# A fused decoder layer: attention scores as 32-row array tiles from one query copy, B's broadcast over 128 rows, and a new instruction order on every engine

### Which function is being tuned?

```python
x = layernorm(x + mamba(x))            # selective scan, 256 inner channels, 16 states
x = layernorm(x + cross_attn(x, ctx))  # 16 heads of 8, sequences of 64
x = layernorm(x + moe(x))              # 8 experts, hidden 512, the best 2 of each token

# cross_attn
wq = (q @ wq_w.T + wq_b).reshape(b, t, H, DH)
wk = (k @ wk_w.T + wk_b).reshape(b, t, H, DH)
scores = einsum('bthd,bshd->bhts', wq, wk) / sqrt(DH)
probs = softmax(scores, axis=-1)
# in the scan, for each time step
dBx = dt[..., None] * Bm[:, :, None, :] * x_conv[..., None]
h = dA_t * h + dBx_t
y_t = einsum('ben,bn->be', h, C_t)
```

### Which lines change?

- The queries are copied once, unmasked (`q_copy`, 512 columns); the two query projections of 256 columns become one of 512.
- `scores` takes a tile pair t at once. Each matmul reads only its 32 rows of queries and keys. In a first step the row groups 0 (into one bank) and 2 (into the other) run, then, behind a wait on a new semaphore, groups 1 and 3. The number of score matmuls is the same.
- `broadcast_b` contracts 128 rows in place of 48. The rows of `bc` that were not there before are cleared once in the setup from a zeroed buffer.
- The order of the work is new on SyncE, TensorE, ScalarE, VectorE and GpSimd. On ScalarE, two decay groups no longer stand between the GELUs 24 to 28 and 29 to 31; the rest of the reordering moves single steps by a few places.

```diff
-A_ORDER = ["x2t", "k", "v0", "router", "out", "v1", "x1t", "q0", "sc00", "sc01", "sc10", "sc11", "comb", "q1",
+A_ORDER = ["x2t", "k", "v0", "router", "out", "v1", "x1t", "q", "sc00", "sc01", "sc10", "sc11", "comb",
...
-        select_r = sb("select_r", [48, NSTATE], F32R)
-        qscale = sb("qscale", [P, 8])
+        select_r = sb("select_r", [P, NSTATE], F32R)
+        q_bias = sb("q_bias", [P, 1])
...
-        bc = sb("bc", [48, 2, TOK], F32R)
+        bc = sb("bc", [P, 2, TOK], F32R)
...
-        qm = sb("qm", [P, 4, TOK // 2])
+        qs = sb("qs", [P, TOK])
...
+        score_half = sem("scores_of_even_groups")
...
-                "x1t": (x1t_done, 1, 1), "q0": (q_done, 8, 4), "q1": (q_done, 8, 8),
+                "x1t": (x1t_done, 1, 1), "q": (q_done, 1, 1),
...
-            def scores(it, c, t, u):
-
-                if t == 0 and u == 0:
+            def scores(it, c, t):
+
+
+                if t == 0:
                     pe.wait_ge(k_done, at(c, 4, 4))
-                name = f"sc{t}{u}"
-                if u == 0:
-                    pe.wait_ge(q_done, at(c, 8, 4 * (t // 2) + 4))
-                wait_bank_read(pe, it, name)
+                    pe.wait_ge(q_done, at(c, 1, 1))
+                for u in range(2):
+                    wait_bank_read(pe, it, f"sc{t}{u}")
                 for g in range(2):
-                    for s in range(2):
-                        q = qm[:, 2 * u + g, (t % 2) * P + s * SEQ:(t % 2) * P + (s + 1) * SEQ]
-                        k = km[:, :, t * P + s * SEQ:t * P + (s + 1) * SEQ]
-                        mm = pe.matmul(a_bank(name)[s * SEQ:(s + 1) * SEQ, g * 256:(g + 1) * 256],
-                                       q, k, start=True, stop=True)
-                mm.then_inc(a_filled, 1)
+                    if g == 1:
+                        pe.wait_ge(score_half, at(c, NT, t + 1))
+                    for u in range(2):
+                        rows = slice(32 * (2 * u + g), 32 * (2 * u + g) + 32)
+                        for s in range(2):
+                            tok = slice(t * P + s * SEQ, t * P + (s + 1) * SEQ)
+                            mm = pe.matmul(a_bank(f"sc{t}{u}")[s * SEQ:(s + 1) * SEQ, g * 256:(g + 1) * 256],
+                                           qs[rows, tok], km[rows, :, tok], start=True, stop=True)
+                        if g == 1:
+                            mm.then_inc(a_filled, 1)
+                        elif u == 1:
+                            mm.then_inc(score_half, 1)
...
-            def q_proj(it, c, half):
-                name = f"q{half}"
-                wait_bank_read(pe, it, name)
-                if half == 0:
-                    pe.wait_ge(x1t_done, at(c, 1, 1))
-                pe.matmul(a_bank(name)[:, 0:256], pc("wq"), x1t[:, half * 256:(half + 1) * 256],
-                          start=True, stop=True).then_inc(a_filled, 1)
+            def q_proj(it, c):
+                wait_bank_read(pe, it, "q")
+                pe.wait_ge(x1t_done, at(c, 1, 1))
+                pe.matmul(a_bank("q")[:], pc("wq"), x1t[:], start=True, stop=True).then_inc(a_filled, 1)
...
-                pe.matmul(b_ps[:], select_r[:, n:n + 1].to_broadcast([48, P]), bc[0:48, q, :],
+                pe.matmul(b_ps[:], select_r[:, n:n + 1].to_broadcast([P, P]), bc[:, q, :],
                           start=True, stop=True).then_inc(b_ready, 1)
...
                     hidden(it, M, 4)
                     hidden(it, M, 5)
                 if A is not None:
-                    scores(it, A, 0, 0)
+                    scores(it, A, 0)
                 if M is not None:
                     project(M, 0, 0)
-                if A is not None:
-                    scores(it, A, 0, 1)
                 if S is not None:
                     broadcast_b(S, 1 - p, 6)
                 if M is not None:
                     hidden(it, M, 6)
                     hidden(it, M, 7)
-                if A is not None:
-                    scores(it, A, 1, 0)
-                    scores(it, A, 1, 1)
+                    project(M, 0, 1)
+                if A is not None:
+                    scores(it, A, 1)
+                if M is not None:
+                    project(M, 0, 2)
...
-            def q_part(A, half, g):
-                if g == 0:
-                    act.wait_ge(a_filled, a_count(A, f"q{half}"))
-
-                act.activation(qm[:, g, :], a_bank(f"q{half}")[:, 0:256], ACT.Identity,
-                               scale=qscale[:, 2 * g:2 * g + 1], bias=qscale[:, 2 * g + 1:2 * g + 2])\
-                    .then_inc(q_done, 1)
+            def q_copy(A):
+                act.wait_ge(a_filled, a_count(A, "q"))
+                act.activation(qs[:], a_bank("q")[:], ACT.Identity, scale=float(DH) ** -0.5,
+                               bias=q_bias[:, 0:1]).then_inc(q_done, 1)
...
+                if O is not None:
+                    gelu(O, 27)
+                if A is not None:
                     k_part(A, 1)
-                if O is not None:
-                    gelu(O, 27)
-                if A is not None:
                     k_part(A, 2)
                     k_part(A, 3)
+                if O is not None:
+                    gelu(O, 28)
+                if A is not None:
                     v_part(A, 0, 0)
-                if O is not None:
-                    gelu(O, 28)
-                if A is not None:
                     v_part(A, 0, 1)
-                if S is not None:
-                    step_decay(S, 1 - p, 3, 0)
-                    step_decay(S, 1 - p, 3, 1)
-                    step_decay(S, 1 - p, 4, 0)
                 if O is not None:
                     gelu(O, 29)
                     gelu(O, 30)
                     gelu(O, 31)
                 if S is not None:
+                    step_decay(S, 1 - p, 3, 0)
+                if M is not None:
+                    x2t_round(M)
+                if S is not None:
+                    step_decay(S, 1 - p, 3, 1)
+                if M is not None:
+                    expert_exp(M)
+                if S is not None:
+                    step_decay(S, 1 - p, 4, 0)
+                if A is not None:
+                    ln_scale(A, 0, x1, 0)
+                    v_part(A, 1, 0)
+                if S is not None:
                     step_decay(S, 1 - p, 4, 1)
-                if M is not None:
-                    x2t_round(M)
-                if A is not None:
-                    v_part(A, 1, 0)
+                if A is not None:
+                    ln_scale(A, 0, x1, 1)
                 if S is not None:
                     step_decay(S, 1 - p, 5, 0)
+                if A is not None:
+                    ln_scale(A, 0, x1, 2)
                 if F is not None:
                     low_copy(F)
-                if A is not None:
-                    ln_scale(A, 0, x1, 0)
+                if S is not None:
+                    step_decay(S, 1 - p, 5, 1)
+                if A is not None:
                     v_part(A, 1, 1)
-                    ln_scale(A, 0, x1, 1)
-                    ln_scale(A, 0, x1, 2)
                     ln_scale(A, 0, x1, 3)
-                if M is not None:
-                    expert_exp(M)
-                if S is not None:
-                    step_decay(S, 1 - p, 5, 1)
+                if S is not None:
+                    step_decay(S, 1 - p, 6, 0)
                 if A is not None:
                     x1t_copy(A)
-                if S is not None:
-                    step_decay(S, 1 - p, 6, 0)
                 if M is not None:
                     gelu(M, 0)
                     gelu(M, 1)
                 if A is not None:
-                    q_part(A, 0, 0)
+                    q_copy(A)
                 if M is not None:
                     gelu(M, 2)
-                if A is not None:
-                    q_part(A, 0, 1)
-                if M is not None:
                     gelu(M, 3)
-                if A is not None:
-                    q_part(A, 0, 2)
-                    q_part(A, 0, 3)
-                if M is not None:
                     gelu(M, 4)
                     gelu(M, 5)
...
-                    ln_scale(O, 2, acc[:, p], 3)
+                if F is not None:
+                    softplus_exp(F, p, 0)
                 if M is not None:
                     gelu(M, 13)
                     gelu(M, 14)
-                if F is not None:
-                    softplus_exp(F, p, 0)
-                    softplus_exp(F, p, 1)
+                if O is not None:
+                    ln_scale(O, 2, acc[:, p], 2)
+                if M is not None:
+                    gelu(M, 15)
...
                 if S is not None:
                     step_decay(S, 1 - p, 13, 0)
-                if M is not None:
-                    gelu(M, 15)
-                if S is not None:
                     step_decay(S, 1 - p, 13, 1)
+                    z_copy(S, 0)
+                if F is not None:
```

(144 more changed lines are left out.)

162 lines of the change are left out of this document (55 added, 107 removed).

### Where does the old version spend its time?

One profiled execution on the slowest core, in us unless ns is written; L12 is line 12 of the kernel. 1 busy time (PEld: TensorE's weight loads), 2 busy tenths in 40 slices (PEclk: granted clock), 3 DMA queues, 4 the chain that ended last, 5 costly groups with the idle time before them and its releaser, 6 DMA issues.

```text
span 1871.1 us, 32124 instructions
## 1 busy us (share of the span) xinstructions
PE 1713.2 (92%) x11432; PEld 1213.9 (65%) x11432; DVE 1492.1 (80%) x2279; ACT 1550.3 (83%) x2339; POOL 1331.6 (71%) x743
## 2 busy tenths in 40 slices
PE   6457789999999999999999999999999999998997
PEld 2124456677766767677666767677676767777886
DVE  4888888888878898888878888788889898885321
ACT  4456588999979899898989999898989898987652
POOL 0998787787877878687878878688787877795000
PEclk8566799999999999999999999999999999999999
DMA  3111111111101211111111211121121211120000
GB/s 157 40 57 52 56 52 57 47 57 43 61 25 51 63 52 62 43 58 41 36 57 53 63 47 57 36 63 33 49 63 52 63 47 47 39 63 1 7 6 7
DMA packets 47194, 91.88 MB, mean 49 GB/s; under 512 B 5424, under 2 KB 5424, under 8 KB 46768
## 3 DMA queue, kind: packets, MB, share of 16 engines
q1 hardware_dynamic: 47024, 89.66, 15.2%
HBM read 84.92 MB, written 4.72 MB: 48 GB/s over the span
## 4 chain that ended last, share of the span: by engine, by line
PE 55%; ACT 24%; issue 9%; DVE 7%; POOL 4%; ACTq 0%; DVEq 0%; POOLq 0%
PE y_ps L399 18%; PE a_ps L546 6%; ACT hid L853 5%; ACT decay L844 5%; PE b_ps L577 4%; PE a_ps L450 3%; ACT L853 3%; PE h_ps L389 3%; ACT L844 3%; PE f_ps L389 2%; POOL state L1518 2%; PE a_ps L435 2%; DVE state L1328 2%; PE h_ps L391 2%; PE h_ps L390 2%
## 5 line engine op out<-in xcount | busy, mean ns | idle before, releaser
L1518 POOL TENSOR_TENSOR state<-state,c_all 128x1024 f32<-128x1024 f32 x256 | 624.1, 2443 | 268.2 <-DVE state L1328 242.6
L1328 DVE TENSOR_TENSOR_SCAN state<-decay,in_ps 128x1024 f32<-128x1024 f32 x256 | 584.6, 2284 | 58.0 <-ACT decay L844 30.9
L1527 POOL TENSOR_TENSOR ysum<-ysum,state 128x1024 f32<-128x1024 f32 x256 | 607.3, 2372 | 12.2
L399 PEld LDWEIGHTS y_ps<-w2s,hid 128*128 128x128 f32 x4096 | 497.2, 192 | 80.3 <-issue 65.8
L399 PE MATMUL y_ps<-w2s,hid 128*128 128x128 f32 x4096 | 527.3, 278 | 11.2 <-DVE acc L1304 11.2
L844 ACT ACTIVATE decay<-dt,par 128x504 f32<-128x504 f32 x512 | 338.0, 705 | 21.5 <-DVE state L1328 20.3
L1321 DVE TENSOR_TENSOR in_ps<-b_ps,du 128x1024 f32<-128x1024 f32 x256 | 313.1, 1223 | 35.9 <-PE b_ps L577 33.6
L853 ACT ACTIVATE hid<-h_ps,par 128x512 f32<-128x512 f32 x256 | 176.7, 690 | 75.7 <-PE h_ps L391 70.4
L1304 DVE SCALAR_TENSOR_TENSOR acc<-y_ps,par,acc 128x128 f32<-128x128 f32 x448 | 125.4, 342 | 100.6 <-PE y_ps L399 100.6
L853 ACT ACTIVATE hid<-f_ps,par 128x512 f32<-128x512 f32 x256 | 176.0, 688 | 23.5 <-PE f_ps L391 21.0
L577 PE MATMUL b_ps<-bc,select_r 48*128 48x512 f32 x256 | 134.4, 525 | 57.1 <-DVE in_ps L1321 56.9
(11 more groups left out here) (129 smaller groups left out, 2696.2 us busy)
## 6 DMA issues: line engine op xcount, KB each, us to landing
c_all<-c_rows SPq DMA_DIRECT2D x256, 256.0 KB, 3.4
xt<-x_t SPq DMA_DIRECT2D x16, 256.0 KB, 3.3
ctxs<-ctx_t SPq DMA_DIRECT2D x16, 256.0 KB, 3.6
xtok<-x_tok SPq DMA_DIRECT2D x16, 256.0 KB, 4.2
out<-acc SPq DMA_DIRECT2D x16, 256.0 KB, 4.8
hid<-w SPq DMA_DIRECT2D x1, 2048.0 KB, 9.7
w2s<-w SPq DMA_DIRECT2D x1, 2048.0 KB, 14.1
par<-params SPq DMA_DIRECT2D x1, 1005.5 KB, 4.9
```

The source lines that it names most:

```text
L399: mm = pe.matmul(y_ps[:, t * P:(t + 1) * P], hid[:, u % HID_RING, t * P:(t + 1) * P], w2s[:, u * D:(u + 1) * D], start=j == 0, stop=j == H ...
L1328: dve.tensor_tensor_scan(state_of(S, n).rearrange("p h t -> p (h t)"), decay[:, n % DECAY_RING].rearrange("p h t -> p (h t)"), in_ps[:].re ...
L1518: pool.tensor_tensor(h, h, c_all[:, n % C_RING, :].unsqueeze(1).to_broadcast([P, HALVES, TOK]), ALU.mult).then_inc(prod_done, 1)
L1527: pool.tensor_tensor(ysum[:, q], ysum[:, q], state_of(S, n), ALU.add).then_inc(add_done, 1)
```

### How long did it take before?

| | before |
|---|---|
| time, median of 3 runs | 1868.38 us |
| the profiled execution: time / span | 1872.92 / 1871.1 us |
| TensorE busy (matmuls) | 1713.2 us, 92% |
| ScalarE (ACT) busy | 1550.3 us, 83% |
| VectorE (DVE) busy | 1492.1 us, 80% |
| GpSimd (POOL) busy | 1331.6 us, 71% |
| chain that ended last | PE 55%, ACT 24%, issue 9%, DVE 7%, POOL 4% |
| granted TensorE clock, mean | 0.955 |

### Faster or slower?

Change in run time: -3.8%.

The changed kernel takes 1797.63 us (median of 4 runs, 1792.42 to 1802.97) against 1868.85 us before. The ratio is 0.9616, 95% interval 0.9581 to 0.9651: 71 us or 3.8% faster. The prediction was 1778 us, 1735 to 1825.

The account below looks back on a forecast made before the run. TensorE was taken to bound, closely followed by ScalarE. From savings of 7.3 and 5.8 us, less 1.5 off the smaller, it took about 5.6 us (4.3 to 7.3) times sixteen chunks: 1868 - 90 = 1778 us, range 1735 to 1825.

Parts of the forecast that it names:

- its two sums: Work saved an iteration: TensorE 7.3 us (broadcast 4.8, scores 2.5), ScalarE 5.8 us (query copies 3.2, table loads 2.6).
- the 1.5 us that it gave back for longer waits: VectorE's scans wait more often on others, so 1.5 us an iteration comes off the smaller sum.
- its way to a slower kernel: 0.30 us not due to row count, 32-row tiles running in turn: some 1964 us; chance of slower 0.05.
- 0.30 us of excess: TensorE, broadcast and next matmul: changing array parts costs 0.30 us, gone with 128 rows, 16 times an iteration: 4.8 us.
- The 32-row tiles: TensorE's scores: row groups side by side at best halve 8.6 us an iteration; with the added waits, 2.5 us saved.
- The rival: TensorE's scores: 32-row tiles run one after the other, 8.6 us more an iteration; chance of a slower kernel 0.05.
- The table loads: ScalarE: one change to exponentials and back goes, two loads of 1.28 us, 2.6 us saved an iteration.
- saved query copies: ScalarE: one copy replaces eight of 0.53 us each and costs at most two of them, saving 3.2 us an iteration.

### Why was the prediction right in its time, and which step of it missed?

The main cause of the 71 us is that TensorE and ScalarE, which hand work to each other, lost 6.6 and 5.7 us of work in every iteration, under orders that let the saving through. In a middle iteration TensorE's busy time fell from 103.7 to 97.1 us, ScalarE's from 97.7 to 92.1, and the iteration from 106.7 to 101.3 us.

**The sizes of the savings.** The prediction had TensorE at 97.0 us and ScalarE at 92.4 us; 97.1 and 92.1 were measured. It expected 5.6 us less an iteration; it was 5.4. There was luck in that: the smaller of its two sums, 5.8 us, less the 1.5 us that it gave back for longer waits is 4.3, and the 5.6 was picked between 4.3 and 7.3 without a working. Sixteen times 5.6 gave 90 us; 71 were measured between the medians. The spacing of one and the same ScalarE copy over the whole run went from 104.5 to 99.4 us, 5.1 us and not 5.4, and the two profiled executions lie 80.5 us apart, more than the medians. VectorE, put at an unchanged 90.3 us, rose by 2.3 us to 93.3. For its way to a slower kernel the prediction put 8.6 us more an iteration on TensorE and multiplied 6 by sixteen without saying why; 6 is about what 104.3 and 8.6 us of busy time exceed the iteration of 107 us by.

**The broadcast over 128 rows.** The prediction laid 0.30 us of excess, at the broadcast and at the matmul behind it, to changing from the whole array to a part of it and back, 4.8 us an iteration. With only the broadcast changed, TensorE was busy 4.2 us less and the kernel took 1821.7 us, 46 us less than before. With the broadcast alone put back in the changed kernel it took 1822.8 us, 25 us more. That the row count was the cause is shown: in the changed kernel the time from the broadcast to the next matmul fell from 0.42 to 0.32 us in the median, and that of a hidden-layer matmul behind it from 0.34 to 0.23. So most broadcasts lost 0.21 us and not 0.30; some 0.09 us stayed at most of them, and why is open. The Trainium skill, page "TensorEngine Tiling (Array Packing)", section "Key Properties", says that a change of the tiling mode drains TensorE; the trace agrees, with 0.10 us at the broadcast and 0.11 us behind it.

**The 32-row tiles.** Two score sets took 2.02 us before (1.86 where they stood directly one behind the other); the pair takes 1.34 us with its wait inside, up to 2.7 us less an iteration where 2.5 were counted. The rival, that the tiles would run one after the other, is out.

**The table loads.** The prediction counted two fewer an iteration, 2.6 us of ScalarE time, and that is what went. With the two put back alone the changed kernel took 1806.7 us, 9 us more, 0.6 us an iteration. Most of this saving lay off the path. What ScalarE's saved query copies are worth was not separated from the new scores.

**The step that missed: the order.** The prediction went from busy time saved to time saved and took from the new order only the two table loads. With both changes to the work and every order as before, the kernel took 1918.0 us, 50 us slower than before; with the new orders it takes 1797.6. So the orders were worth 120 us on the changed work, of which the two table loads are 9. The change of queries and scores cost 104 us alone in the old orders and gains 45 us together with the new ones (the changed kernel with the 48-row broadcast, 1822.8 against 1868.0). The sum came out right because the new orders let through what was saved; the prediction had no evidence for that and should have said so.

**Why the old orders lose.** Two things stood in the trace with the pairs in the old orders: TensorE waited up to 3.15 us for VectorE's shift, and its granted clock fell to the lower of its two levels, 1.2 GHz, for most of 12 us around the second pair. With single sets of 32-row tiles in the old places the waits were gone, the clock still averaged 0.93 over the middle iterations (0.99 with the old sets), and the time was 1922.6 us. So the waits are not needed for the loss, and the lower clock accounts for some 5 us an iteration in both, an estimate from TensorE's busy time (102.3 and 106.6 us an iteration against 99.5 with the broadcast alone). It falls right behind the score sets, where TensorE shows as busy 3.93 of 4 us. The Trainium skill, page "TensorE: Matmul & The Clock Gate", section "What's actually happening", says that the clock is set by how busy the engine has been; no idle time in these rows accounts for the fall behind the single sets. In the changed kernel the first two pairs stand 5.2 us apart and the clock stays at 1.00 there. Why the clock falls in one arrangement and not in the other is open: neither the spacing of the sets, nor their 32 rows, nor the wait inside them was varied by itself. Swapped banks are not the reason: with the old banks kept, 1924.6 us.

**Which engine's order.** TensorE's does not do it alone, and the others do not do it without ScalarE's. With only TensorE's order new the kernel took 2037.4 us: of 500 us it waited 19.8 for VectorE to free the bank of the scan's broadcast and 18.4 for ScalarE to free those of the hidden units. With every order but ScalarE's new it took 1865.7 us, with the clock at 0.98 and TensorE waiting 3.8 us an iteration for GELUs, against 0.2 us in the changed kernel. The orders of VectorE, GpSimd and SyncE were always changed together and not told apart.

### What carries over to other kernels?

Where two engines bound a pipeline in turns, count the saved work on each, and then ask if the hand-written orders still fit: here the same work ran at 1798, 1866, 1918 or 2037 us by order alone. When fewer rows go into a matmul between matmuls of the full array, look at the starts around it; here padding it to 128 rows with zeroed data gave 46 us in the kernel before and 25 us in the changed one. After any change to TensorE's work, read the granted clock in stretches of some microseconds before laying the loss to waits.

### What did the runs show of the hardware?

- The granted clock fell to half of full speed (0.50 over one stretch of 4 us) behind score sets of 32 rows by 64 columns although the profile has TensorE busy 3.93 of these 4 us; with sets of all 128 rows in the same places of the order it stayed at 1.00.
- A broadcast of 48 rows between matmuls of 128 took 0.42 us to the next start, one of 128 rows 0.32 us in the median and 0.23 at its shortest; a full matmul of 512 columns behind it took 0.34 and 0.23 us.
- VectorE's addition of two SBUF operands (128x512) took 1914 ns in the mean after the change and 940 before, with a shortest of 0.67 us. Two of them in the changed kernel, and GpSimd beside them:

```profile
894.53 4.43 DVE L1346 TENSOR_TENSOR dt<-dt,du 128x512 f32<-128x512 f32 x2
```

```profile
893.26 2.37 POOL L1498 TENSOR_TENSOR state<-state,c_all 128x1024 f32<-128x1024 f32 x1
895.78 2.64 POOL L1507 TENSOR_TENSOR ysum<-ysum,state 128x1024 f32<-128x1024 f32 x1
```

  The two additions end at 898.96 us, 0.5 us behind GpSimd's second instruction. The other kernels bear it out: where GpSimd stood idle meanwhile (single sets of 32-row tiles in the old orders) two such additions took 1.29 us, where it ran for 0.4 us of them (the kernel before) 1.53 us, and where it ran for 2.3 to 3.7 us (the changed kernel) 3.4 to 4.4 us. The Trainium skill, page "SBUF — State Buffer", section "SBUF: two separate sides", says that such a VectorE instruction and a GpSimd one that reads SBUF lock each other out for a whole instruction; the trace agrees. The 31 us more of VectorE busy time (60.0 against 28.9 us) are there under the new orders; no run moved these additions by themselves.
- A table load of ScalarE took 1283 ns in the mean in every kernel.
